# One load queue, a row spread by TensorE, a reordered middle and one pipeline per pair of runs in a macaron block with a routed FFN

## The chip, the cores and the metric

The kernel runs on one core of one Trainium2 chip. The metric is the device time in microseconds (us) of one execution; a kernel's time is the median of its runs. Below, TensorE is also called PE, VectorE DVE, ScalarE ACT, GpSimd POOL and SyncE SP, as the profile does.

## The reference

Three residual layers on 4096 tokens (8 sequences of 512) of width 128:

```python
x = x + 0.5 * ffn(layernorm(x))      # routed FFN, first time
x = x + mixer(layernorm(x))
x = x + 0.5 * ffn(layernorm(x))      # the same weights, second time

def ffn(x):                          # 8 experts, hidden width 512, two experts per token
    logits = x @ Wr.T + br
    weights = softmax(top_k(logits, 2))
    z = x + sum over the two experts e: weight_e * (gelu(x @ W1[e].T + b1[e]) @ W2[e].T + b2[e])
    return layernorm(z) * ln_w + ln_b

def mixer(x):
    x1 = x @ w1.T + b                # then a depthwise conv of 3 taps along the sequence
    u = silu(conv(x1))
    h_t = h_(t-1) * sigmoid(A) + u_t * B          # 16 states per channel, in order of the sequence
    s = sum(h * C) + D_ssm * u
    return (s * silu(x @ v1.T + bv)) @ w2.T + b2
```

## The kernel before

**Tiling.** The tokens form two groups g of 2048, each held as 128 partitions by 16 steps; four steps are a quad. Each group goes through the FFN twice, which makes four runs: r = 0 and 1 are the groups' first FFN, r = 2 and 3 their second. Runs 0 and 1 form the first pair, 2 and 3 the second, and the two mixers lie between the pairs, group 0's ahead of group 1's.

**A run.** A norm is found from the rows' statistics (`measure` L1054, `find_norm` L1065; `apply_norm` on VectorE or ScalarE). TensorE turns the rows quad by quad (`turn_resid` L781 through `turn` L770, as transposes against an identity), ScalarE copies them to SBUF (`turn_rows` L625, L629), TensorE multiplies them by the router's weights, 16 matmuls of 8 columns in fp32 (`logits` L797, line L803; each is two instructions in the profile). VectorE picks the two experts of a token (`choose` L1120), TensorE counts (`ranks` L808), and `place_slots` L1154 gives each token two slots in a DRAM array sorted by expert; an expert's tokens fill whole tiles of 256 slots. `place_owners` L1182 notes whose tile each is, three words of eight tiles; TensorE and VectorE read those as registers, and ScalarE's first gelu of a pair waits for the owners of both runs. The rows are split in a high and a low fp16 part, ScalarE making the high one (`split_high` L616, L622), VectorE the low one (`split_low` L1111, L1117), and GpSimd scatters them with 32 indirect DMAs (`scatter` L502, L514) into the array, which was zeroed before (L396).

**Tiles.** A run has 23 tiles. SyncE loads each with a transposing DMA (L429), four ahead; the first of a pair waits until every scatter DMA of the run has landed. TensorE makes the hidden values (`hidden`, L847 to 849), ScalarE the gelu (L653) and its high part (L657), VectorE the low part (L1268, `split_hidden`), TensorE two tiles later (LAG is 2) the result (`result`, L864 to 868), VectorE takes it with the bias (L1277, `take_result`), and SyncE stores it (L436). The walk over the tiles is `run_tiles` L352, once for each run; at the end of a run the last two results are made and taken before the next run's first tile is begun. When all tiles of a run are stored, GpSimd gathers the results (`gather` L519, L530, 32 indirect DMAs, one semaphore for each quad) and VectorE adds them up, weighted (`collect_pick` L1333, L1338, once for each of the two picks); run 0's and run 2's are collected during the pair's second run, from its tile 6 on (COLLECT_FROM, L364), run 1's in the middle and run 3's at the end.

**Weights.** ScalarE issues the loads of W1 and W2 (2 MB each) and, between them, of W1's last row copied to all 128 partitions (two loads of 1 MB), after x of group 0 has landed. VectorE subtracts the last row from the others (`fold_last_row` L1215, L1220), so that a row whose last element is left out still gives the product, finds the largest value (`find_largest` L1225), and the two engines split the weights in two fp16 parts (`weights_hi` L641, `weights_lo` L1255). The other loads, and the zeroing of the slot arrays, are issued by SyncE (from L379).

**What sets the order.** Every engine follows a program written out by hand, with semaphores between them. TensorE's auxiliary products share a ring of PSUM banks in the order of one list (`aux`, L259 to 276), which TensorE has to follow. `settle` waits for an instruction's end before the next; steps that aren't settled may overlap. The programs that the change touches: SyncE from L378, GpSimd L469, ScalarE L572 (its middle from L702), TensorE L768 (its program from L977), VectorE L1037 (its program from L1406).

## Time and profile before

| | us |
|---|---|
| median of 3 runs | 558.47 (557.06 to 560.02) |
| the profiled execution | 558.02 |
| its span in the profile | 556.0 |
| PE busy | 367.9 (66%) |
| DVE busy | 421.4 (76%) |
| ACT busy | 308.5 (55%) |
| POOL busy | 293.6 (53%) |

The profile takes one execution apart by engine. Busy times are sums over stages with different limits, so no engine is the bound of the whole. Stages in the trace: the start up to TensorE's first tile at 84.15 us, the first pair, the middle with the mixers, the second pair, and the tail with the last gathers. A timeline row gives the start, the duration, engine, line, operation, output and inputs with shapes, a count where equal instructions stand together, and in brackets how long the engine stood idle before and what released it. PEclk is the clock that the chip granted TensorE, as a share of its 2.4 GHz.

### The profile page before, as it was taken

The page shows a single profiled execution, that of the slowest core. Times are in us where ns is not written, and L with a number is a line of the kernel's source. Part 1 is how long each engine was busy: PE and PEld are TensorE (multiplying, and loading weights), DVE is VectorE, ACT ScalarE, POOL GpSimd, SP SyncE. Part 2 cuts the span into 40 slices and gives each one's busy share as a digit, 9 for nine tenths or more (in the row PEclk, how much of TensorE's full clock was granted, in tenths as well). Part 3 has the DMA queues.
Part 4 walks back from the last instruction along what each step waited for, and adds up shares of the span by engine and source line. Part 5 has one row for each costly group of instructions (what it writes and reads, how often), then busy time and mean ns, then how long its engine had stood idle before and what let it go on. Part 6 is the DMA issues. An engine that isn't in the chain of part 4 may idle for free.

```text
span 556.0 us, 12976 instructions
## 1 busy us (share of the span) xinstructions
PE 367.9 (66%) x4133; PEld 343.8 (62%) x4133; DVE 421.4 (76%) x1132; ACT 308.5 (55%) x385; POOL 293.6 (53%) x297
## 2 busy tenths in 40 slices
PE   2570008999899994198838986079998999950000
PEld 2570006999889993198737986059998899940000
DVE  5698973888678998955997578828765588983877
ACT  1443907888598884252426814568886888850000
POOL 3257778883077730787000177777700677408770
PEclk9999999999999998599955998579999999995555
DMA  8954813664456641212000011146544567513221
GB/s 295 423 154 114 306 62 101 141 143 124 97 109 145 154 111 48 52 44 53 6 1 2 9 49 53 48 114 143 145 111 106 97 144 153 122 53 118 70 68 48
DMA packets 96878, 60.26 MB, mean 108 GB/s; under 512 B 63280, under 2 KB 87600, under 8 KB 96048
## 3 DMA queue, kind: packets, MB, share of 16 engines
q1 hardware_dynamic: 88048, 36.34, 26.3%
q0 software_dynamic: 8192, 16.79, 11.5%
q10 hardware_dynamic: 576, 6.29, 2.7%
q8 instruction: 40, 0.66, 0.5%
q14 instruction: 22, 0.18, 0.1%
HBM read 18.46 MB, written 28.87 MB: 85 GB/s over the span
## 4 chain that ended last, share of the span: by engine, by line
PE 45%; DVE 17%; POOL 17%; issue 9%; ACT 6%; DMA 5%; ACTq 1%; DVEq 0%; SPq 0%; POOLq 0%
POOL stage L530 10%; PE z_ps L847 7%; PE z_ps L849 7%; PE y_ps L864 7%; PE z_ps L848 7%; PE y_ps L866 6%; POOL slot_x L514 6%; PE y_ps L868 6%; DVE st L1062 2%; ACT hid L653 2%; DMA slot_y<-tile_y 1%; PE z_ps L803 1%; ACT xn L612 1%; DMA stage<-slot_y,slots 1%; DVE halves L1117 1%
## 5 line engine op out<-in xcount | busy, mean ns | idle before, releaser
L530 POOL DMA_INDIRECT stage<-slot_y,slots x128 | 139.5, 1090 | 133.3 <-issue 79.2
L514 POOL DMA_INDIRECT slot_x<-halves,slots x128 | 146.3, 1143 | 106.4 <-DVE halves L1117 68.3
L653 ACT ACTIVATE hid<-z_ps,scales 128x1024 f32<-128x1024 f32 x92 | 102.3, 1112 | 32.2 <-PE z_ps L849 31.6
L1268 DVE SCALAR_TENSOR_TENSOR split_buf<-hid,scales,split_buf 128x1024 f16<-128x1024 f32 x46 | 59.3, 1290 | 31.9 <-ACT split_buf L657 30.5
L1268 DVE SCALAR_TENSOR_TENSOR turned<-hid,scales,turned 128x1024 f16<-128x1024 f32 x46 | 59.3, 1288 | 31.6 <-ACT turned L657 29.4
L864 PE MATMUL y_ps<-W2T,turned 128*128 x368 | 64.3, 219 | 4.4 <-DVE tile_y L1277 2.7
L864 PE MATMUL y_ps<-W2T,split_buf 128*128 x368 | 64.3, 219 | 4.2 <-DVE tile_y L1277 2.7
L868 PE MATMUL y_ps<-W2T,turned 128*128 x368 | 64.0, 219 | 0.0
L866 PE MATMUL y_ps<-W2T,turned 128*128 x368 | 64.0, 219 | 0.0
L868 PE MATMUL y_ps<-W2T,split_buf 128*128 x368 | 64.0, 219 | 0.0
L866 PE MATMUL y_ps<-W2T,split_buf 128*128 x368 | 64.0, 219 | 0.0
L847 PE MATMUL z_ps<-tile_x,W1T 128*128 128x256 f16 x184 | 51.1, 278 | 14.3 <-DMA tile_x<-slot_x 13.4
L657 ACT ACTIVATE split_buf<-hid,scales 128x1024 f16<-128x1024 f32 x46 | 52.8, 1149 | 4.4 <-PE y_ps L868 0.4
L657 ACT ACTIVATE turned<-hid,scales 128x1024 f16<-128x1024 f32 x46 | 52.8, 1148 | 4.1
L1338 DVE SCALAR_TENSOR_TENSOR xn<-stage,share,xn 128x128 f32<-128x128 f32 x128 | 36.4, 346 | 23.9 <-DMA stage<-slot_y,slots 23.7
L848 PE MATMUL z_ps<-tile_x,W1T 128*128 128x256 f16 x184 | 51.1, 278 | 0.0
L849 PE MATMUL z_ps<-tile_x,W1T 128*128 128x256 f16 x184 | 51.1, 278 | 0.0
L1277 DVE SCALAR_TENSOR_TENSOR tile_y<-y_ps,scales,vec 128x256 f32<-128x256 f32 x92 | 43.7, 478 | 3.7 <-DMA slot_y<-tile_y 3.1
L864 PEld LDWEIGHTS y_ps<-W2T,turned 128*128 128x128 f16 x368 | 35.9, 98 | 6.0 <-issue 5.5
L612 ACT ACTIVATE xn<-resid,shift,rstd 128x128 f32<-128x128 f32 (+1 forms) x76 | 30.2, 480 | 16.9 <-DVE shift L1087 16.9
L864 PEld LDWEIGHTS y_ps<-W2T,split_buf 128*128 128x128 f16 x368 | 35.9, 98 | 5.8 <-issue 5.3
L866 PEld LDWEIGHTS y_ps<-W2T,turned 128*128 128x128 f16 x368 | 35.9, 98 | 0.6
(244 smaller groups left out, 953.7 us busy)
## 6 DMA issues: line engine op xcount, KB each, us to landing
slot_y<-tile_y SPq DMA_DIRECT2D x92, 128.0 KB
slot_x<-tile_y SPq DMA_DIRECT2D x2, 2816.0 KB, 16.6
resid<-in_x SPq DMA_DIRECT2D x8, 256.0 KB, 13.5
stage<-in_W1T ACTq DMA_DIRECT2D x1, 2048.0 KB, 11.5
stage<-in_W2T ACTq DMA_DIRECT2D x1, 2048.0 KB, 20.8
slot_x<-halves,slots POOLq DMA_INDIRECT x128, 2.2
stage<-slot_y,slots POOLq DMA_INDIRECT x128, 2.5
T<-in_W_last ACTq DMA_DIRECT2D x1, 1024.0 KB, 14.3
```

Of the source, the lines that this page charges most:

```text
L514: pool.indirect_dma_start(out=slot_x[g], in_=halves[:, g, j, :], in_offset=None, out_offset=bass.IndirectOffsetOnAxis(ap=slots[:, g, k, j: ...
L530: pool.indirect_dma_start(out=stage[:, g, k, j, :], out_offset=None, in_=slot_y[g], in_offset=bass.IndirectOffsetOnAxis(ap=slots[:, g, k, ...
L653: nc.scalar.activation(hid[:, half], z_ps[half][:, :, :], ACT.Gelu, scale=INV1).then_inc(gelu_done, 1)
L657: nc.scalar.activation(hid_hi[tile.slot], hid[:, half], ACT.Copy, scale=SH).then_inc(hi_ready, 1)
L847: nc.tensor.matmul(z, w_hi, x_hi, start=True, stop=False)
L848: nc.tensor.matmul(z, w_hi, x_lo, start=False, stop=False)
L849: ins = nc.tensor.matmul(z, w_lo, x_hi, start=False, stop=True)
L864: nc.tensor.matmul(y, hid_hi[tile.slot][:, c, at], w_hi, start=(c == 0 and s == 0), stop=False, skip_group_check=True)
L866: nc.tensor.matmul(y, hid_hi[tile.slot][:, c, at], w_lo, start=False, stop=False, skip_group_check=True)
L868: ins = nc.tensor.matmul(y, hid_lo[tile.slot][:, c, at], w_hi, start=False, stop=(c == FC - 1), skip_group_check=True)
L1268: nc.vector.scalar_tensor_tensor(hid_lo[tile.slot], hid[:, half], SH, hid_hi[tile.slot], ALU.mult, ALU.subtract).then_inc(h_ready, 1)
L1277: nc.vector.scalar_tensor_tensor(tile_y[:, half], y_ps[half][:, 0:2 * D].rearrange("p (s d) -> p s d", s=2), INVY, bias, ALU.mult, ALU.add ...
```

## The change

SyncE issues every load. `ssm_in`, which ScalarE waits for, comes ahead of x, the router's weights and bias and W1's last row (now one row of 16 KB in all) behind it, then the zeroing of group 0's slots, W1, W2, `same_c`, and x of group 1. The last row is spread over the partitions by 8 matmuls of TensorE into PSUM (`spread_last`), two of them ahead of `ranks(0)`, and VectorE subtracts it from there in 8 pieces. GpSimd makes `ones` and the identity first, and at the start ScalarE applies the norm to all four quads instead of sharing them with VectorE; `find_norm` waits for one load less. TensorE turns all four quads before the router's matmuls. Before the turns (7), before each pair behind a wait for the scatter (8 each) and before the first mixer behind a wait for the sum of group 0 (9) it runs matmuls whose result isn't used (`warm_up`).

Both runs of a pair are walked as one pipeline of 46 tiles (`run_pair`): the results of a run's last two tiles are made along with the hidden values of the next run's first two. Collection starts at tile 8 instead of 6 and waits for each pick by itself (one semaphore for a quad's pick). After the second pair the last two results are taken before `find_norm`. `find_norm` gets to the inverse root by one step of a higher order and one Newton step instead of three, with two operations that aren't settled. In the second mixer ScalarE applies the norm of x(2) for two quads at once ahead of the gates, and `ranks(2)` stands ahead of conv(1, 1) instead of behind it.

```diff
-        last_row = [a[:, :, :].rearrange("p a b -> p (a b)") for a in (T, U)]
+        last_row = [a[0:1, :, :].rearrange("p a b -> p (a b)") for a in (T, U)]
...
+            sp.dma_start(ssm_in[:, :], ssm_rows).then_inc(ssm_in_ready, 16)
             for k in range(QUADS):
                 load_x(0, k)
-            sp.dma_start(WrT[:, :], WrT_in).then_inc(small_in, 16)
-            sp.dma_start(ssm_in[:, :], ssm_rows).then_inc(ssm_in_ready, 16)
+            sp.dma_start(WrT[:, :], WrT_in).then_inc(router_in, 16)
             sp.dma_start(br_bc[:, :], br.to_broadcast([P, EXPERTS])).then_inc(small_in, 16)
-            sp.dma_start(same_c[:, :], same_channel).then_inc(ssm_in_ready, 16)
+            for h in range(2):
+                sp.dma_start(last_row[h], W1_last[:, h * W_HALF:(h + 1) * W_HALF]).then_inc(last_in, 16)
...
             zero_slots(0)
+            sp.dma_start(w1_in, W1T_in).then_inc(ffn_in, 16)
+            sp.dma_start(w2_in, W2T_in).then_inc(ffn_in, 16)
+            sp.dma_start(same_c[:, :], same_channel).then_inc(same_in, 16)
             for k in range(QUADS):
                 load_x(1, k)
...
         def _(act):
-            for k in range(QUADS):
-                act.wait_ge(x_in[0][k], 16)
-            act.dma_start(w1_in, W1T_in).then_inc(ffn_in, 16)
-            for h in range(2):
-                act.dma_start(last_row[h], W1_last[:, h * W_HALF:(h + 1) * W_HALF].to_broadcast([P, W_HALF]))\
-                    .then_inc(ffn_in, 16)
-            act.dma_start(w2_in, W2T_in).then_inc(ffn_in, 16)
...
+            def warm_up(count):
+                for _ in range(count):
+                    nc.tensor.matmul(y_ps[1][:, 0:P], ones[:, :], ones[:, :], start=True, stop=True)
+            def spread_last(n):
+                key = ("last", 0, n)
+                wait_bank(pe, key)
+                h, at = divmod(512 * n, W_HALF)
+                nc.tensor.matmul(bank(key), ones[0:1, :], last_row[h][:, at:at + 512], start=True, stop=True)\
+                    .then_inc(aux_full, 1)
...
             def fold_last_row():
-                dve.wait_ge(ffn_in, 16 * 4)
-                for h in range(2):
-                    at = slice(h * W_HALF, (h + 1) * W_HALF)
-                    ins = nc.vector.tensor_tensor(w1_in[0:P - 1, at], w1_in[0:P - 1, at], last_row[h][0:P - 1],
+                dve.wait_ge(ffn_in, 16 * 2)
+                for n in range(LAST_PARTS):
+                    key = ("last", 0, n)
+                    at = slice(512 * n, 512 * n + 512)
+                    wait_unit(dve, key)
+                    ins = nc.vector.tensor_tensor(w1_in[0:P - 1, at], w1_in[0:P - 1, at], bank(key)[0:P - 1],
                                                   ALU.subtract)
...
 # TensorE's program
-            pe.wait_ge(pool_const, 2)
-            pe.wait_ge(small_in, 16 * SMALL_LOADS)
-            centre_sums()
+            pe.wait_ge(ones_ready, 1)
+            warm_up(7)
+            pe.wait_ge(pool_const, 1)
             turn_resid(0, 0)
             turn_resid(0, 1)
+            pe.wait_ge(router_in, 16)
+            centre_sums()
+            turn_resid(0, 2)
+            turn_resid(0, 3)
             pe.wait_ge(centred, 1)
...
+            for k in range(QUADS):
+                logits(0, k)
+            pe.wait_ge(last_in, 16 * 2)
+            for n in range(EARLY_PARTS):
+                spread_last(n)
+            pe.wait_ge(pool_const, 2)
             ranks(0)
+            for n in range(EARLY_PARTS, LAST_PARTS):
+                spread_last(n)
...
-            for g in range(GROUPS):
-                tiles(g)
+            pe.wait_ge(scattered[0], 16 * 2 * STEPS)
+            warm_up(8)
+            tiles(0)
...
+            pe.wait_ge(combined, 1)
+            warm_up(9)
             for k in range(QUADS):
                 turn_normed("aT", 0, ("a", 0), k)
...
+            ranks(2)
             conv(1, 1)
-            ranks(2)
             gate_product(1, 3)
...
 # pairs
-        def run_tiles(eng, r, step):
+        def run_pair(eng, first, step, start_run):
             owned = []
-            for i in range(TILES):
+            for m in range(GROUPS * TILES):
+                r, i = first + m // TILES, m % TILES
+                if i == 0:
+                    start_run(r)
                 if i % WORD_TILES == 0:
-                    owned += tile_experts(eng, r, i)
-                n = r * TILES + i
-                before = (tile_at(n - LAG), owned[i - LAG]) if i >= LAG else None
-                step(i, tile_at(n), owned[i], before)
+                    owned += tile_experts(eng, r, i)[0:min(WORD_TILES, TILES - i)]
+                n = first * TILES + m
+                before = (tile_at(n - LAG), owned[m - LAG]) if m >= LAG else None
+                step(r, i, tile_at(n), owned[m], before)
...
-        COLLECT_FROM = 6
+        COLLECT_FROM = 8
...
+            def tiles(first):
+                rest = run_pair(dve, first, step, start_run)
+                if first == 0:
+                    find_norm(("c", 0), LN_EPS_FFN)
                 for tile, e in rest:
                     take_result(tile, e)
+                if first != 0:
+                    find_norm(("c", 2), LN_EPS_FFN)
...
-                wait_gathered(dve, g, r // GROUPS + 1, [quad])
+                wait_gathered(dve, g, r // GROUPS + 1, [quad], [k])
...
 # find_norm
-                for _ in range(3):
-                    settle(nc.vector.tensor_tensor(t1[:, at], scale, scale, ALU.mult))
-                    settle(nc.vector.tensor_tensor(t1[:, at], t1[:, at], var[:, at], ALU.mult))
-                    settle(nc.vector.scalar_tensor_tensor(scale, t1[:, at], 1.5, scale, ALU.add, ALU.mult))
+                settle(nc.vector.tensor_tensor(t1[:, at], scale, scale, ALU.mult))
+                settle(nc.vector.tensor_tensor(t1[:, at], t1[:, at], var[:, at], ALU.mult))
+                nc.vector.tensor_scalar(var[:, at], var[:, at], 2.25, None, ALU.mult)
+                settle(nc.vector.scalar_tensor_tensor(t1[:, at], t1[:, at], 5.0 / 3.0, t1[:, at], ALU.add, ALU.mult))
+                settle(nc.vector.scalar_tensor_tensor(scale, t1[:, at], 1.25, scale, ALU.add, ALU.mult))
+                settle(nc.vector.tensor_tensor(t1[:, at], scale, scale, ALU.mult))
+                nc.vector.tensor_scalar(scale, scale, 1.5, None, ALU.mult)
+                settle(nc.vector.tensor_tensor(t1[:, at], t1[:, at], var[:, at], ALU.mult))
+                settle(nc.vector.scalar_tensor_tensor(scale, t1[:, at], 1.5, scale, ALU.add, ALU.mult))
...
 # middle, ScalarE
-            silu_gates(1, 0)
-            silu_gates(1, 1)
-            silu_gates(1, 2)
-            apply_norm(("x", 2), 0)
-            split_high(2, 0)
+            for k in (0, 1):
+                apply_norm(("x", 2), k)
+                split_high(2, k)
+            for k in (0, 1, 2):
+                silu_gates(1, k)
+            apply_norm(("x", 2), 2)
+            split_high(2, 2)
             copy_conv(1, 1)
             silu_gates(1, 3)
-            apply_norm(("x", 2), 1)
-            split_high(2, 1)
-            copy_conv(1, 2)
-            apply_norm(("x", 2), 2)
-            split_high(2, 2)
-            copy_conv(1, 0)
             apply_norm(("x", 2), 3)
             split_high(2, 3)
+            copy_conv(1, 2)
+            copy_conv(1, 0)
```

## Rows read from the trace of the kernel before

**Rows 1.** Timeline of the start: start us, us, engine, line, operation, shapes, [idle before <-releaser]

```profile
4.39 1.64 DVE L1062 BATCH_NORM_STATS2 st<-resid 128x6 f32<-128x128 f32 x8 [4.39 <-DMA resid<-in_x]
...
10.45 1.28 ACT L683 ACT_TABLE_LOAD   x1 [10.45 <-issue]
...
21.16 0.29 DVE L1127 TENSOR_TENSOR lg<-z_ps,rstd 128x128 f32<-128x128 f32 x1 [3.99 <-PE z_ps L803]
...
32.54 1.34 POOL L514 DMA_INDIRECT slot_x<-halves,slots  x1 [15.33 <-DVE halves L1117]
```

**Rows 2.** Timeline where the first pair of runs starts.

```profile
78.38 0.16 DVE L1196 CAST owners<-owners_f 1x3 int32<-1x3 f32 x1
...
80.85 2.60 SPq L429 DMA_TRANSPOSE tile_x<-slot_x  x2
...
84.15 0.39 PE L847 MATMUL z_ps<-tile_x,W1T 128*128 128x256 f16 x1 [13.40 <-DMA tile_x<-slot_x]
...
86.99 1.28 ACT L653 ACT_TABLE_LOAD   x1 [17.79 <-PE z_ps L849]
```

**Rows 3.** Timeline, TensorE: groups of router matmuls at the start and between the mixers.

```profile
17.63 3.42 PE L803 MATMUL z_ps<-WrT,hid 128*128 128x8 f32 x16
...
276.99 0.96 PE L803 MATMUL z_ps<-WrT,hid 128*128 128x8 f32 x8
```

**Rows 4.** Timeline, ScalarE: gelu of tiles 22 (last of run 0), 26 and 27.

```profile
145.29 1.11 ACT L653 ACTIVATE hid<-z_ps,scales 128x1024 f32<-128x1024 f32 x1 [0.30 <-PE z_ps L849]
...
159.49 1.11 ACT L653 ACTIVATE hid<-z_ps,scales 128x1024 f32<-128x1024 f32 x1
...
162.14 1.11 ACT L653 ACTIVATE hid<-z_ps,scales 128x1024 f32<-128x1024 f32 x1 [0.30 <-PE z_ps L849]
```

**Rows 5.** Timeline of the middle, between the two pairs of runs.

```profile
255.58 2.31 DVE L1338 SCALAR_TENSOR_TENSOR xn<-stage,share,xn 128x128 f32<-128x128 f32 x8 [6.77 <-DMA stage<-slot_y,slots]
...
300.81 0.27 ACT L597 ACTIVATE turned<-y_ps 128x124 f32<-128x124 f32 x1
...
304.89 1.64 ACT L612 ACTIVATE xn<-resid,shift,rstd 128x128 f32<-128x128 f32 x4
...
311.24 0.69 DVE L1117 TENSOR_TENSOR halves<-xn,halves 128x508 f16<-128x508 f32 x1 [3.33 <-ACT halves L622]
...
360.11 0.16 DVE L1196 CAST owners<-owners_f 1x3 int32<-1x3 f32 x1
```

**Rows 6.** Windows: PE, PEld, DVE, ACT, POOL busy us (instructions); PEclk; DMA; GB/s.

```profile
20.00:31.00 11.00, 2.08 (x9) 1.89 (x9) 8.75 (x30) 4.32 (x10) 0.00 (x0) 1.00 1.01 414
...
234.40:238.20 3.80, 3.76 (x18) 3.56 (x19) 3.73 (x16) 3.56 (x9) 3.19 (x3) 0.50 0.20 52
...
238.30:242.00 3.70, 3.70 (x35) 3.70 (x35) 2.33 (x2) 3.54 (x6) 3.09 (x3) 1.00 0.09 22
```

**Rows 7.** Timeline: two stretches in which VectorE and GpSimd work together.

```profile
35.26 2.27 DVE L1220 TENSOR_TENSOR stage<-stage,T 127x2048 f32<-127x2048 f32 x1
...
35.45 5.12 POOL L514 DMA_INDIRECT slot_x<-halves,slots  x1 [0.30 <-issue]
...
258.83 1.22 DVE L1381 TENSOR_TENSOR_SCAN states<-chunk_decay,y_ps 128x512 f32<-128x512 f32 x1
...
259.27 0.94 POOL L530 DMA_INDIRECT stage<-slot_y,slots  x1 [0.30 <-issue]
```

**Rows 8.** DMA issues of line L396, the zeroing of a slot array, two issues.

```profile
DMA to landing us min/median/max: 10.6/16.6/22.5
```

**Rows 9.** Timeline of the end: last pair, then the last collection.

```profile
493.31 0.22 PE L864 MATMUL y_ps<-W2T,turned 128*128 x1 [1.03 <-DVE tile_y L1277]
...
494.48 0.18 DVE L1084 TENSOR_TENSOR t<-rstd 128x16 f32<-128x16 f32 x1
...
496.85 0.88 DVE L1277 SCALAR_TENSOR_TENSOR tile_y<-y_ps,scales,vec 128x256 f32<-128x256 f32 x2 [0.32 <-DVE shift L1087]
...
544.31 2.31 DVE L1338 SCALAR_TENSOR_TENSOR xn<-stage,share,xn 128x128 f32<-128x128 f32 x8 [0.79 <-DMA stage<-slot_y,slots]
```

134 lines of the change are left out of this document (67 added, 67 removed).

## Prediction

> **What bounds the kernel now.** I read the chain of waits first. It runs through five stages: the start, the first pair of runs, the middle with the two mixers, the second pair, the tail. In each I then asked the timeline what ends last.
>
> Start: ScalarE issues the weight loads until 10.45 us; it also copies the turned rows for the router, so the logits are late, and VectorE stands idle 3.99 us before it reads them at 21.16 [rows 1]. From the logits it makes the slots, and GpSimd's first scatter DMA starts at 32.54 [rows 1]. Undisturbed, such a DMA takes 0.96 us and 0.30 of issue, 40.5 for the 32 of a run. SyncE's transposing load waits for all of them (80.85), TensorE for the load (84.15), ScalarE for the first tile (86.99) [rows 2]. The clock column says 1.00 for this stretch, but it has no record before its first change; 16 router instructions take 3.42 us here, 0.214 each, and 8 take 0.96, 0.12 each, between the mixers [rows 3]. So I take TensorE to be at 1.2 GHz up to the first tiles.
>
> Pairs: one gelu follows another after 2.65 us (159.49 to 162.14) with a wait for TensorE in front, but across the run boundary four tiles take 14.20 us (145.29 to 159.49) [rows 4]. TensorE is the bound, and the boundary drains it.
>
> Middle: the scatter of run 2 ends last again. Its slots wait for VectorE's split of the second quads, and that for ScalarE (3.33 us idle before 311.24) [rows 5]. Tail: 32 gathers, which start when the last tile is stored, then the last quad's collection and norm.
>
> **The change part by part.** All times are of the profiled execution, 558.02 us with a span of 556.0, 0.45 under the median of 558.47.
>
> 1. Start, logits. ScalarE no longer issues loads. What it waits for is issued first, where x's first quad stands now, which is there at 4.39; a table load of 1.28 follows [rows 1], so it is free by about 6. x comes one issue (0.45 us) later: the first turn starts at about 4.9. TensorE turns four quads; a stretch of 18 instructions that are nearly all turns takes 3.76 us at 1.2 GHz [rows 6], which makes 3.4 for 16, and 4.3 with the sums of the router's rows and the hand-overs. Then 32 router instructions follow. Low clock: 4.9 + 4.3 + 32 x 0.214 = 16.1, with the hand-over 16.4. Full clock: the turns end at about 8, and 32 x 0.12 = 3.8 make it 12.1. choose also needs find_norm: 8 stats take 1.64 [rows 1], 16 take 3.3, centring and find_norm about 3.6 more, so it is there at 11.8 by estimate. The seven warm-up matmuls give TensorE work right up to the turns. I take 13.0, nearer to the full clock, since a clock that rises during the turns still finds nearly all router instructions. VectorE's work from there to the scatter keeps its length (21.16 to 32.54): scatter at 24.4, **8.2 us earlier** (4.8 to 9.1). The two early spreads stand on TensorE ahead of ranks(0) while VectorE is in choose for over 5 us; they cost nothing, and 1 to 2 us if that cover went.
>
> Whether a warm-up followed by turns raises the clock is open. In the middle the clock was granted at 0.50 while TensorE turned without a gap, and at 1.00 in the stretch right behind [rows 6]: work that was nearly all turns came before a rise. The Trainium skill ("TensorE: Matmul & The Clock Gate", Part 4) says that transposes do not engage the full clock. By that rule the start would stay at 1.2 GHz and the whole be 530.7 us, which is the first rival below; the trace's rows do not agree with it.
>
> 2. Start, scatter. The third scatter DMA takes 5.12 us, not 0.96, just while VectorE subtracts W1's last row with both inputs in SBUF (2.27 us, twice) [rows 7]. In the change one input lies in PSUM. An operation of that kind, the scan at 258.83, leaves the gather beside it at 0.94 [rows 7]. So **4.2 us** come off (0 if the stall has another cause; no more than 4.2). The new form, 8 subtractions of 512 columns at about 0.7, is 1.2 us longer on VectorE.
>
> 3. Loads. SyncE now has 7.2 MB behind x: the zeros, W1, W2, and then x of group 1. At the 414 GB/s of 20 to 31 us [rows 6] W2 is there at about 6.9 + 17.4 = 24.3; at the slowest comparable rate, 2.8 MB of zeros in 10.6 us [rows 8], at 33.4. I take 26, nearer to the first, which is of the same loads. VectorE comes to the subtraction at about 27.2 (8.2 earlier), so nothing waits. From there to owners(1), on which ScalarE's first gelu waits, it is 6 us ahead of now: 78.4 [rows 2] becomes 72.3, against a first tile through TensorE at 74. The cover is thin: W2 after 29 costs its delay in full, at 33.4 some 4.5 us. The zeros, which landed 22.5 us after their issue beside ScalarE's queue and 10.6 the second time [rows 8], have to land by 24.4; they do at 15.6, and at 27.6 (by the longer row) it would cost 3.2. Queued behind W2 on SyncE are x(1) and the scan's constants; x(1) is wanted from 28 on, the constants only in the pair. The one-row loads, the memset order on GpSimd and the new semaphores move nothing that is waited for.
>
> 4. Warm-up before each pair. TensorE waits for the scatter and then runs 8 matmuls while the tile loads for 3.3 us (80.85 to 84.15) [rows 2]; behind that wait stand only the tiles. The first tile now takes 2.84 us up to the gelu's table load (84.15 to 86.99) [rows 2], at 1.2 GHz; less a hand-over of 0.28 that is 2.56 of matmuls, and half of it, 1.28, is the most that the full clock can give. If the warm-up itself runs low it takes about 3.5 us, and can delay the tile by 0.2. I take **0.6 each, 1.2** (-0.4 to 2.6).
>
> 5. One pipeline. Four tiles across the boundary take 4 x 2.65 = 10.6 instead of 14.2 [rows 4]: **3.6 each, 7.2**. The next run's loads are prefetched already, and the gathers that start there have their picks collected two tiles later and one at a time. VectorE's work for a tile with a pick goes above 2.65 us for two tiles in four and below it in the next two; TensorE has two tiles of slack.
>
> 6. Middle. The last measure now falls in the last step, so find_norm and the last stores come 0.65 us later after the first pair, and the gathers with them. Waiting for one pick instead of two gives half of its 2.31 us back, 1.15, where VectorE now stands 6.77 us before 255.58 [rows 5]. find_norm's ten last operations, from 494.48 to 0.32 before 496.85, take 0.205 each [rows 9], each settled before the next; two of the nine steps now need no settling, at half of that, so it is 0.2 shorter, twice on the way to a(1). Together ScalarE ends its aT copies 1.1 earlier (0.4 of it from steps so settled in the norms between): at 300.0 instead of 301.1 (300.81 + 0.27) [rows 5]. There it now takes two quads of x(2) at once, 2.2 us each (1.64 [rows 5] and the split behind it), and the second split on VectorE starts at 304.5 instead of 311.24: **6.7 earlier** (5.0 if the upstream 1.1 is lost and 0.6 more; 7.4 where choose ends). ranks(2), moved ahead of a conv of 2.7 us, is ready by then. The gates wait 4.4 us longer on ScalarE, but the convs on TensorE end the mixer's input as before, and VectorE comes to the scans 3 us earlier: owners(3) goes from 360.11 [rows 5] to about 357, just before the first gelu of the pair wants it at 358. The nine warm-up matmuls end when a(0) is there; the scans wait for the gathers anyway, so I give them nothing.
>
> 7. End. find_norm no longer stands before the last two stores. They were taken from 496.85 on, 0.88 for both, so the last at 497.3; its y is ready by 494.9, since its matmuls start at 493.31 and the 24 of them end 1.5 later [rows 9]. With a hand-over of 0.1 that is **2.3**. At the last quad one pick is already in when the last gather lands (544.31) [rows 9]: half of 2.31, 1.15, and find_norm 0.2: **1.4**.
>
> Sum: 8.2 + 4.2 + 1.2 + 7.2 + 6.7 + 2.3 + 1.4 = 31.2. 558.0 - 31.2 = 526.8, and on the median **527.3 us**. The bounds: least 4.8 + 0 - 0.4 + 7.0 + 5.0 + 2.0 + 1.0 = 19.4 (539.1), most 9.1 + 4.2 + 2.6 + 7.2 + 7.4 + 2.4 + 1.5 = 34.4 (524.1).
>
> **The rivals.**
> - The clock stays low at the start (16.4 instead of 13.0): 530.7. For it: no row up to 84 us shows a router matmul at 0.12, though turns stood between them [rows 3]. Against: none of these had a stretch of other matmuls right ahead, and the clock rose behind turns in the middle [rows 6]. This is where the rule of the Trainium skill's clock-gate page leads.
> - The scatter's stall comes not from the two SBUF inputs: 4.2 back, 531.5. For it: SyncE's tiny transfers for the scan run at the same time. Against: [rows 7].
> - The middle gives less: the gates that ScalarE puts off hold the mixer up, owners(3) stays at 360.1 and the gelu waits for it; that costs 2, or 4 if the convs slip too: 529 to 531.
> - Slower than before: one queue carries everything, and W2 lands late. Each microsecond after 29 counts in full. The other parts give 18.8 from the first gelu on, plus nothing ahead of it, so the first gelu may be 18 us later than now, W2 at 60: 7.2 MB at 136 GB/s. At 100 GB/s W2 is there at 79 and the whole takes 577 us. For it: a queue's order is kept, and W1 waits behind the zeros. Against: 414 GB/s [rows 6].
>
> **How the numbers follow.** Forecast (all terms near their values, 523 to 530): 0.55. Low clock 0.15, stall 0.1, middle 0.1, two of these at once (533 to 540) 0.06, slower 0.02, and no gain worth the name 0.02. The predicted time is the forecast's. The range reaches from 521, somewhat under the most that the bounds give (524.1), to 540, the least (539.1) with 1 us over. What a measurement here can tell from no change is 0.5%, 2.8 us; faster by more than that are all cases but the last two: 0.96.
>
> **What would show it.** Right: the scatter's first DMA at 24 to 25 and its third near 1 us; router matmuls at 0.12; the first tile at 71 to 73; gelus 2.65 apart through tile 26; the scatter of run 2 starting 6.7 us sooner after the first pair's last gelu than now; the last gather's landing followed by four operations of collection. Wrong: a wait for W2 in front of the subtraction, a first gelu that waits for owners, or gaps before gelus beyond tile 23.

## The result, and the profile after

The changed kernel takes **532.76 us** (median of 4 runs, 530.93 to 533.57) against 558.45: a ratio of 0.954, with a 95% interval of 0.952 to 0.957. That is 25.7 us off, where 31.2 were forecast. The profiled execution took 533.57 with a span of 531.9; the sum below is made between the two spans, 556.0 - 531.9 = 24.1.

The start first. The rows are of the timeline of the changed kernel: TensorE's warm-up, turns and router, VectorE's first use of the logits, GpSimd's first DMA, one beside the subtraction of the last row, and that subtraction.

```profile
1.07 3.36 PE L825 MATMUL y_ps<-ones 128*128 128x128 f32 x14 [1.07 <-POOL ones L493]
...
5.13 1.94 PE L778 MATMUL aux_ps<-ident,resid 128*128 128x128 f32 x8 [0.70 <-DMA resid<-in_x]
...
9.39 6.83 PE L808 MATMUL z_ps<-WrT,hid 128*128 128x8 f32 x32
...
16.37 0.29 DVE L1162 TENSOR_TENSOR lg<-z_ps,rstd 128x128 f32<-128x128 f32 x1 [3.70 <-PE z_ps L808]
...
27.80 1.34 POOL L528 DMA_INDIRECT slot_x<-halves,slots  x1 [18.08 <-DVE halves L1152]
...
33.24 0.96 POOL L528 DMA_INDIRECT slot_x<-halves,slots  x1 [0.31 <-issue]
...
32.33 2.47 DVE L1257 TENSOR_TENSOR stage<-stage,z_ps 127x512 f32<-127x512 f32 x4
```

32 router instructions take 6.83 us, 0.213 each, as in [rows 3]: the clock is still at 1.2 GHz, the logits are read at 16.37 instead of 21.16 [rows 1], and not at 13.0. The scatter starts at 27.80 instead of 32.54. The DMA beside the subtraction now takes 0.96 (5.12 in [rows 7]).

Where the pairs start, SyncE's first load, TensorE's first tile, and in the second pair also TensorE's warm-ups (eight, in 16 instructions), VectorE's owners(3) and ScalarE's start of the first gelu (its table load):

```profile
71.27 1.30 SPq L443 DMA_TRANSPOSE tile_x<-slot_x  x1
...
74.78 0.28 PE L865 MATMUL z_ps<-tile_x,W1T 128*128 128x256 f16 x1
...
340.11 1.19 SPq L443 DMA_TRANSPOSE decay<-slot_x  x1
...
340.23 3.75 PE L825 MATMUL y_ps<-ones 128*128 128x128 f32 x16 [3.37 <-DMA slot_x<-halves,slots]
...
344.33 0.28 PE L865 MATMUL z_ps<-decay,W1T 128*128 128x256 f16 x1 [0.34 <-DMA decay<-slot_x]
...
345.38 0.16 DVE L1231 CAST owners<-owners_f 1x3 int32<-1x3 f32 x1
...
345.97 1.28 ACT L659 ACT_TABLE_LOAD   x1 [6.10 <-PE z_ps L867]
```

The first pair's first tile begins at 74.78 instead of 84.15 [rows 2], at 0.11 us a matmul (the next begins at 74.90) and so at the full clock. In the second pair the tile begins 4.22 us after SyncE's load was issued, 3.51 in the first (74.78 - 71.27). Most of the 4.22 us are the warm-ups themselves: at the low clock they take 3.75 us and end at 343.98, and behind them TensorE waits another 0.34 for the load. VectorE has owners(3) at 345.54, 0.43 ahead of the gelu.

The seam between the runs of the first pair, on ScalarE (gelu of tiles 26 and 27), TensorE, and SyncE's queue of loads (L443) and stores (L450):

```profile
145.26 1.11 ACT L659 ACTIVATE hid<-z_ps,scales 128x1024 f32<-128x1024 f32 x1 [0.29 <-PE z_ps L867]
...
149.02 1.11 ACT L659 ACTIVATE hid<-z_ps,scales 128x1024 f32<-128x1024 f32 x1 [1.41 <-PE z_ps L867]
...
147.50 0.28 PE L865 MATMUL z_ps<-readout,W1T 128*128 128x256 f16 x1 [0.94 <-DMA readout<-slot_x]
...
136.74 1.19 SPq L443 DMA_TRANSPOSE decay<-slot_x  x1
...
138.76 5.66 SPq L450 DMA_DIRECT2D slot_y<-tile_y  x3
...
144.46 1.19 SPq L443 DMA_TRANSPOSE readout<-slot_x  x1
```

From tile 22 to 26 the pitch is 2.65 us throughout. Tile 27 comes 1.1 us late, and TensorE waits for its load: SyncE issued none between 137.9 and 144.46.

The end, on VectorE and GpSimd:

```profile
472.87 0.48 DVE L1314 SCALAR_TENSOR_TENSOR tile_y<-y_ps,scales,vec 128x256 f32<-128x256 f32 x1 [0.66 <-DMA slot_y<-tile_y]
...
475.92 0.94 POOL L544 DMA_INDIRECT stage<-slot_y,slots  x1 [18.21 <-issue]
...
478.47 3.38 POOL L544 DMA_INDIRECT stage<-slot_y,slots  x1 [0.30 <-issue]
...
478.55 2.49 DVE L1395 TENSOR_TENSOR xn<-xn,vec 128x512 f32<-128x512 f32 x4
...
517.83 1.39 POOL L544 DMA_INDIRECT stage<-slot_y,slots  x1 [0.30 <-issue]
...
521.54 1.14 DVE L1378 SCALAR_TENSOR_TENSOR xn<-stage,share,xn 128x128 f32<-128x128 f32 x4 [1.85 <-DMA stage<-slot_y,slots]
```

One gather takes 3.38 us beside VectorE's scaling, and the last quad's last pick is there 3.71 us after its gather was begun.

By stages, from starts in the timelines (us; "gather" and "scatter" are the first of 32 DMAs, a tile is TensorE's first matmul of it, the landing is where VectorE can collect):

| stage | before | after | forecast gain | gain |
|---|---|---|---|---|
| to the scatter of run 0 | 32.54 | 27.80 | 8.2 | 4.74 |
| scatter to SyncE's first load | 48.31 | 43.47 | 4.2 | 4.84 |
| first load to first tile, both pairs | 3.30 + 3.16 | 3.51 + 4.22 | | -1.27 |
| tile 0 to 3, both pairs | 9.28 + 9.52 | 8.02 + 8.24 | 1.2 with the row above | 2.54 |
| tile 22 to 27 and the same in the second pair | 16.86 + 16.80 | 14.35 + 14.22 | 7.2 | 5.09 |
| last tile of pair 1 to the scatter of run 2 | 108.28 | 101.70 | 6.7 | 6.58 |
| that scatter to SyncE's first load | 43.45 | 43.20 | 0 | 0.25 |
| last tile to the last gathers | 12.83 | 11.08 | 2.3 | 1.75 |
| the 32 gathers, first to last start | 41.33 | 41.91 | 0 | -0.58 |
| last gather's start to its landing | 2.56 | 3.71 | 0 | -1.15 |
| landing to the end | 11.70 | 10.31 | 1.4 | 1.39 |

The gains add up to 24.2. So 3.4 us of the forecast are missing at the logits, 2.1 at the seams and 2.3 at the end.

### The profile page after: what moved, and what is told of

Its sections match the earlier page's. It is cut to its first block, busy times and chain, and to the rows that moved or that the text cites. A ratio compares the mean times of both kernels' runs of the same rounds, so it can differ in the third digit from the quotient of the medians.

```text
span 531.9 us, 13160 instructions
## 1 busy us (share of the span) xinstructions
PE 386.2 (73%) x4213; PEld 356.4 (67%) x4213; DVE 416.0 (78%) x1130; ACT 312.8 (59%) x393; POOL 281.5 (53%) x297
## 3 DMA queue, kind: packets, MB, share of 16 engines
q0 software_dynamic: 8192, 16.79, 12.4%
## 4 chain that ended last, share of the span: by engine, by line
PE 45%; DVE 19%; POOL 16%; issue 9%; DMA 6%; ACT 4%; SPq 0%; DVEq 0%; ACTq 0%; POOLq 0%
POOL stage L544 10%; PE z_ps L865 7%; PE z_ps L866 7%; PE y_ps L882 7%; PE z_ps L867 7%; PE y_ps L884 7%; PE y_ps L886 7%; POOL slot_x L528 6%; DVE st L1092 2%; DMA stage<-slot_y,slots 2%; ACT xn L618 1%; PE z_ps L808 1%; DVE xn L1378 1%; DMA slot_y<-tile_y 1%; DVE halves L1152 1%
## 5 line engine op out<-in xcount | busy, mean ns | idle before, releaser
L544 POOL DMA_INDIRECT stage<-slot_y,slots x128 | 131.8, 1030 | 129.3 <-issue 76.6
L528 POOL DMA_INDIRECT slot_x<-halves,slots x128 | 141.7, 1107 | 106.6 <-DVE halves L1152 67.8
L865 PE MATMUL z_ps<-tile_x,W1T 128*128 128x256 f16 x184 | 50.2, 273 | 2.4 <-ACT hid L659 1.6
L867 PE MATMUL z_ps<-tile_x,W1T 128*128 128x256 f16 x184 | 50.2, 273 | 0.0
L866 PE MATMUL z_ps<-tile_x,W1T 128*128 128x256 f16 x184 | 50.1, 273 | 0.0
L618 ACT ACTIVATE xn<-resid,shift,rstd 128x128 f32<-128x128 f32 (+1 forms) x84 | 33.6, 481 | 18.4 <-DVE shift L1122 18.4
L882 PEld LDWEIGHTS y_ps<-W2T,turned 128*128 128x128 f16 x368 | 36.0, 98 | 3.5 <-issue 3.0
L882 PEld LDWEIGHTS y_ps<-W2T,split_buf 128*128 128x128 f16 x368 | 36.0, 98 | 3.3 <-issue 2.8
L884 PEld LDWEIGHTS y_ps<-W2T,split_buf 128*128 128x128 f16 x368 | 36.0, 98 | 0.5
```

Of the source, the lines that this page charges most:

```text
L528: pool.indirect_dma_start(out=slot_x[g], in_=halves[:, g, j, :], in_offset=None, out_offset=bass.IndirectOffsetOnAxis(ap=slots[:, g, k, j: ...
L544: pool.indirect_dma_start(out=stage[:, g, k, j, :], out_offset=None, in_=slot_y[g], in_offset=bass.IndirectOffsetOnAxis(ap=slots[:, g, k, ...
L865: nc.tensor.matmul(z, w_hi, x_hi, start=True, stop=False)
L866: nc.tensor.matmul(z, w_hi, x_lo, start=False, stop=False)
L867: ins = nc.tensor.matmul(z, w_lo, x_hi, start=False, stop=True)
L882: nc.tensor.matmul(y, hid_hi[tile.slot][:, c, at], w_hi, start=(c == 0 and s == 0), stop=False, skip_group_check=True)
```

## The experiments

All are edits of the changed kernel, timed against the kernel before on the same chip. The time of one program varies by 3 us and more between executions (530.93 to 533.57 for the changed kernel), and the traces differ in when the clock is granted, so stages are compared in the traces, and the medians beside them. Each column of the table is one execution; the last row has the medians.

| stage | after | no warm-up | one walk | steady start | tail from PSUM | middle undone | store held | all | all, 12 warm-ups |
|---|---|---|---|---|---|---|---|---|---|
| logits read at | 16.37 | 16.11 | 15.72 | 11.92 | 16.32 | 13.60 | 16.49 | 12.22 | 13.87 |
| scatter of run 0 to tile 0 | 46.99 | 47.84 | 48.03 | 48.37 | 47.16 | 48.34 | 48.12 | 47.00 | 48.33 |
| tile 0 to 3 | 8.02 | 9.28 | 8.38 | 9.29 | 8.24 | 8.51 | 8.51 | 8.06 | 8.69 |
| seam (22 to 27) | 14.35 | 14.36 | 13.25 | 14.22 | 14.20 | 14.33 | 14.21 | 13.25 | 13.25 |
| last tile to scatter of run 2 | 101.70 | 101.72 | 101.73 | 101.64 | 101.60 | 105.55 | 101.19 | 101.35 | 101.86 |
| that to the second pair's first tile | 47.42 | 45.97 | 47.37 | 47.44 | 47.31 | 49.26 | 47.54 | 45.99 | 48.57 |
| tile 46 to 49 | 8.24 | 9.50 | 9.04 | 9.01 | 8.56 | 8.24 | 9.60 | 12.49 | 8.54 |
| 32 gathers at the end | 41.91 | 41.86 | 41.59 | 41.85 | 38.88 | 41.66 | 41.62 | 38.99 | 38.89 |
| last gather to second pick's collection | 3.72 | 3.89 | 3.70 | 3.52 | 3.56 | 3.62 | 2.74 | 2.54 | 2.67 |
| span | 531.9 | 533.7 | 531.0 | 530.4 | 528.9 | 536.2 | 533.1 | 524.3 | 526.9 |
| median of the runs | 532.76 | 534.2 | 531.76 | 531.74 | 530.56 | 538.97 | 532.71 | 526.55 | 526.39 |

**The clock at the start.** Two runs ask for it. The first takes all warm-ups away:

```diff
-                for _ in range(count):
+                for _ in range(0):
```

> The changed kernel (532.8 us) without any warm-up matmul; the waits ahead of them stay. Theory: the warm-ups raise the clock only where regular matmuls run right up to the work that counts, that is before each pair. Then both first tiles go back to half speed, 1.25 us each later, the start stays as it is (its router matmuls are at 0.21 us with the warm-up already), and the middle does not move: 534.5 to 535.3 us. Rival 1: the warm-ups do nothing, since the first tile's own matmuls bring the clock up soon enough: 532.5 to 533. Rival 2: the warm-up before the second pair is what made the first transposing load there take 4.2 us instead of 3.2: then that load is back at 3.2 and the sum is only +1.4, 534.2.

534.2 us (ratio 0.958, 0.954 to 0.961). The logits were read at 16.11, in the changed kernel's trace at 16.37: there the seven warm-ups at the start gave nothing. Both pairs' first three tiles lost 1.26. The second pair's first tile came 2.77 us after its load instead of 4.22:

```profile
344.77 0.39 PE L865 MATMUL z_ps<-decay,W1T 128*128 128x256 f16 x1 [6.02 <-DMA decay<-slot_x]
```

So warm-ups are worth 1.26 in each pair, but eight of them cost 1.45 in the second: the sum is near zero there. The time is Rival 2's, and the load does come later with the warm-ups. But 1.10 of the 1.45 would be lost with a prompt load too, since the warm-ups end only 3.87 us after the load's issue; the late load adds the wait of 0.34 behind them.

The second run makes the start steady:

```diff
-        aux = units(0, ("xT", (0, 1))) + [("centre",)] + units(0, ("xT", (2, 3))) + [("logits", 0)]
+        aux = units(0, ("xT", ALL)) + [("centre",), ("logits", 0)]
...
-            warm_up(7)
+            warm_up(9)
             pe.wait_ge(pool_const, 1)
-            turn_resid(0, 0)
-            turn_resid(0, 1)
+            for k in range(QUADS):
+                turn_resid(0, k)
             pe.wait_ge(router_in, 16)
             centre_sums()
-            turn_resid(0, 2)
-            turn_resid(0, 3)
...
-            measure(("x", 0), 0, 1, 2)
+            measure(("x", 0), 0, 1, 2, 3)
...
-            measure(("x", 0), 3)
```

> The changed kernel with nine warm-up matmuls at the start instead of seven, so that they reach up to the first turn, and with the sums of the router's rows behind all four turns instead of between them. Theory: in the changed kernel TensorE stood still for 0.70 us between warm-up and turns, and for another 0.1 to 0.4 around the sums of the router's rows, and that kept the clock at 1.2 GHz; turns themselves do raise it (it was granted 1.00 at 37.02 us, right behind 3.5 us of turns). Without the gaps the router's instructions take 0.12 us instead of 0.21, the logits are there at 12.5 to 13.5 instead of 16.4, and the scatter of run 0 starts 3 to 3.8 us earlier: 529 to 530 us. Rival (turns do not raise the clock, or not in time): router instructions stay at 0.21, the logits come 0 to 0.5 later: 532.5 to 533.3.

The timeline of its start, and a window of it (columns as in [rows 6]):

```profile
1.06 4.21 PE L825 MATMUL y_ps<-ones 128*128 128x128 f32 x18 [1.06 <-POOL ones L493]
...
5.07 1.51 PE L778 MATMUL aux_ps<-ident,resid 128*128 128x128 f32 x8
...
8.04 3.74 PE L808 MATMUL z_ps<-WrT,hid 128*128 128x8 f32 x32 [0.46 <-DVEq L1246]
...
11.92 0.29 DVE L1160 TENSOR_TENSOR lg<-z_ps,rstd 128x128 f32<-128x128 f32 x1
...
6.05:12.80 6.75, 6.29 (x50) 5.68 (x49) 5.76 (x34) 3.27 (x8) 3.29 (x9) 1.00 1.05 399
```

The router's instructions take 0.117 us at a granted clock of 1.00, and the logits are read at 11.92, 4.45 earlier: the theory's mechanism. In the whole only 1.0 us came of it (531.74; ratio 0.953, 0.951 to 0.956): in this execution the scatter took 1.4 longer beside the splitting of the weights, the clock came up only behind the first pair's first tile, 1.3, and later in the second pair, 0.8. That the earlier start is the cause of these losses isn't shown: in the table a scatter of 48.12 us also goes with late logits (16.49, the held store) and one of 47.00 with early ones (12.22, all together).

The windows of the run with one walk, which has the changed kernel's start, show what the seven did:

```profile
4.25:7.60 3.35, 1.97 (x14) 1.38 (x14) 2.48 (x13) 1.20 (x2) 2.86 (x12) 1.00 1.02 366
...
7.65:15.60 7.95, 7.95 (x40) 7.92 (x38) 4.01 (x26) 4.62 (x11) 1.68 (x6) 0.50 1.03 362
```

The clock was granted at 4.22, right behind the warm-up, and taken back at 7.63; in between TensorE had turns with pauses. In six executions with this start the logits were read at 13.60, 13.96, 15.72, 16.32, 16.37 and 16.49; in five with the steady one (the runs below that contain it included) at 11.92, 12.22, 12.59, 13.87 and 14.08. So the steady start is earlier, but it doesn't always keep the clock: in its last two executions the clock was granted at 6.75 and 6.63 and taken back at 10.16 and 10.05, while TensorE was at the router's matmuls without a pause.

**The seam.** SyncE's loads and stores in one walk over the pair's 46 tiles:

```diff
-            for r in range(RUNS):
-                g = r % GROUPS
-                if g == 0:
-                    start_run(r)
...
-                for i in range(TILES + LAG):
-                    if i + RING < TILES:
-                        load_tile(r, i + RING)
...
+            for first in range(0, RUNS, GROUPS):
+                start_run(first)
+                for i in range(RING):
+                    load_tile(first, i)
+                for m in range(GROUPS * TILES + LAG):
+                    n = m + RING
+                    if n < GROUPS * TILES:
+                        if n == TILES:
+                            start_run(first + 1)
+                        load_tile(first + n // TILES, n % TILES)
+                    if m >= LAG:
+                        store_tile(first + (m - LAG) // TILES, (m - LAG) % TILES)
```

> The changed kernel with SyncE's loads and stores of a pair in one walk over 46 tiles, as the other engines' programs have it; nothing else. Theory: the 3.75 us between the hidden matmuls of tiles 26 and 27 (and 3.62 between 72 and 73) is SyncE's doing: at the end of a run it stores the last two tiles before it issues the load of the next run's fifth tile, which comes two tiles (5.3 us) late. With one walk the pitch there is 2.65 and each pair is 1.0 to 1.1 us shorter: 530.6 to 530.8 us. Rival: TensorE waits there for something that is tied to the seam itself (the second run's scatter, or the gathers that begin at that time and share the queues): the gap stays, 532.5 to 533.

```profile
142.14 0.36 SPq L450 DMA_DIRECT2D slot_y<-tile_y  x1
...
142.54 1.53 SPq L443 DMA_TRANSPOSE tile_x<-slot_x  x1
...
146.00 1.11 ACT L656 ACTIVATE hid<-z_ps,scales 128x1024 f32<-128x1024 f32 x1 [0.29 <-PE z_ps L864]
...
148.65 1.11 ACT L656 ACTIVATE hid<-z_ps,scales 128x1024 f32<-128x1024 f32 x1 [0.29 <-PE z_ps L864]
```

Loads and stores alternate, gelus stay 2.65 apart, and both seams take 13.25 = 5 x 2.65: 1.10 and 0.97 less, as the theory has it. The median, 531.76 (ratio 0.951, 0.948 to 0.955), moved by 1.0, within what the clock moves.

**The stall of an indirect DMA.** One more operation of the old form behind the new subtraction:

```diff
             fold_last_row()
+            nc.vector.tensor_tensor(V[:, :, :].rearrange("p a b -> p (a b)"), w1_in[:, 0:W_HALF], w2_in[:, 0:W_HALF],
+                                    ALU.subtract)
             find_largest()
```

> The changed kernel with one more operation on VectorE behind the subtraction of the last row: 2048 columns, both inputs in SBUF, the shape that the subtraction had before (2.27 us); its result isn't used. Theory: such an operation holds up the indirect DMA that GpSimd issues beside it until it ends, and that was the 5.12 us of before. One scatter DMA of run 0 takes 1.9 to 3.3 us instead of 0.96, and as all 32 are on the path the first tile starts 0.9 to 2.3 us later: 533.7 to 535.1 us. VectorE itself is 2.3 later at owners(1) (76.1), still just ahead of the first gelu's table load. Rival: the 5.12 came from something else that the change moved away (SyncE's small transfers for the scan, the larger loads): every scatter DMA beside the new operation stays at 0.95 to 1.0 and the time at 532.5 to 533.

```profile
33.03 2.29 DVE L1460 TENSOR_TENSOR V<-stage 128x2048 f32<-128x2048 f32 x1
...
33.37 2.79 POOL L528 DMA_INDIRECT slot_x<-halves,slots  x1 [0.30 <-issue]
...
32.11 0.96 POOL L528 DMA_INDIRECT slot_x<-halves,slots  x1 [0.31 <-issue]
```

The DMA that begins beside it takes 2.79 and ends 0.84 after it; the one ahead of it, beside the subtraction from PSUM, 0.96. The time is 535.04 (ratio 0.958, 0.951 to 0.964). Of the 3.66 us by which the scatter to tile 0 grew, 1.83 are this DMA; others beside the splitting of the weights, which has two inputs in SBUF as well, account for 1.5 (1.51 and twice 2.02, where the changed kernel had 1.12 and once 2.02).

If so, the tail must gain from PSUM too:

```diff
-            scale_rows(("c", 2), 0, 1, 2, 3)
-            add_rows(0, 0, 1, 2, 3)
+            scale_and_add(("c", 2), 0, 1, 2, 3)
...
+                    scaled = banks[2 + quad].rearrange("p (j d) -> p j d", d=D)
+                    ins = nc.vector.tensor_tensor(scaled, xn[:, g, 4 * quad:4 * quad + 4],
+                                                  w_ps.unsqueeze(1).to_broadcast([P, 4, D]), ALU.mult)
...
+                    ins = nc.vector.tensor_tensor(resid[:, g, at], resid[:, g, at],
+                                                  banks[2 + quad].rearrange("p (j d) -> p j d", d=D), ALU.add)
...
-                scale_rows(("c", 3, k), k)
-                add_rows(1, k)
+                scale_and_add(("c", 3, k), k)
```

> The changed kernel with the last two scalings and sums (of the norm behind the second pair, and of each quad at the end) taking one of their two inputs from PSUM, at the same length; one copy of 0.2 us is added. Theory: an operation of VectorE with both inputs in SBUF holds up the indirect DMA that GpSimd issues beside it; in the changed kernel one gather takes 3.38 us beside such operations at 478.47 and the last one 1.39. From PSUM all gathers take 0.95, the 32 of them end 2.4 to 2.8 earlier, and the last landing is no longer late: 529.8 to 530.4 us. Rival: the gathers are slow there because the stores of the last tiles and of the output use the same DMA engines: nothing moves, 532.5 to 533.

```profile
478.66 0.95 POOL L544 DMA_INDIRECT stage<-slot_y,slots  x1 [0.30 <-issue]
...
478.97 2.48 DVE L1568 TENSOR_TENSOR z_ps<-xn,aux_ps 128x512 f32<-128x512 f32 x4
```

VectorE's operations are as long as before, and the gather beside them takes 0.95. The 32 gathers take 38.88 instead of 41.91, 3.0 less: 530.56 us (ratio 0.950, 0.948 to 0.953). That the last landing would be earlier too was wrong: 3.56 against 3.72.

**The last landing.** SyncE holds one output store:

```diff
                 sp.wait_ge(x_final, n + 1)
+                if n == 3:
+                    wait_gathered(sp, 1, 2, [QUADS - 1])
```

> The changed kernel in which SyncE holds the output store of the last but one quad until the last gather has landed. In the changed kernel this store is issued at 518.48 us, while the last gather is under way; that gather lands 3.6 us after its start, 2.5 in the kernel before, where the store came behind it. Theory: the two share the DMA engines, and the gather lands 0.7 to 1.1 earlier when the store waits: 531.7 to 532.1 us. Rival: the last gather is late for another reason (GpSimd's own 1.39 us beside VectorE): it lands as late as now, 532.5 to 533.

```profile
522.80 1.14 DVE L1380 SCALAR_TENSOR_TENSOR xn<-stage,share,xn 128x128 f32<-128x128 f32 x4 [1.14 <-DMA stage<-slot_y,slots]
```

The second pick is collected 2.74 us after the last gather's start instead of 3.72: 1.0 less, as the theory has it. In the eight traces without the hold it is 3.43 to 3.89, in the five with it 2.54 to 2.74. The rival is out: with the tail from PSUM the last gather itself was short (0.95), and its pick was collected as late as before (3.56). The median did not show the gain (532.71; ratio 0.953, 0.948 to 0.958); in the profiled execution tile 46 to 49 took 9.60.

**The middle.** The order of before, on ScalarE and for the ranks:

```diff
-            for k in (0, 1):
-                apply_norm(("x", 2), k)
-                split_high(2, k)
-            for k in (0, 1, 2):
-                silu_gates(1, k)
+            silu_gates(1, 0)
+            silu_gates(1, 1)
+            silu_gates(1, 2)
+            apply_norm(("x", 2), 0)
+            split_high(2, 0)
...
-            ranks(2)
             conv(1, 1)
+            ranks(2)
```

> The changed kernel with the middle's order of before in two places: ScalarE applies the norm of x(2) quad by quad between the gates, and the ranks of run 2 stand behind conv(1, 1). Theory: this order was the wait of before (3.33 us ahead of the second split), and holds 5.5 to 5.8 us of the gain: the scatter of run 2 starts 107.3 us after the last tile of the first pair is begun instead of 101.7, 538 to 539 us. Rival: most of the middle's gain comes from what lies ahead of it (each pick collected by itself, the warm-ups ahead of a(0), the shorter norm): then no more than 2 us are lost, 533 to 535.

```profile
294.36 0.69 DVE L1154 TENSOR_TENSOR halves<-xn,halves 128x508 f16<-128x508 f32 x1 [3.33 <-ACT halves L628]
```

The 3.33 us of waiting are back, to the hundredth [rows 5]. The scatter starts 3.85 later, not 5.6, and the second pair's first tile 5.69 (154.81 instead of 149.12 behind the first pair's last): 538.97 us (ratio 0.967, 0.962 to 0.973). That 5.69 and the median agree with the theory is in part luck. Of the 5.69, 1.32 arose in the scatter, where no DMA waits for rows (each starts 0.30 behind the one before) but two take 1.47 and 3.03 us beside VectorE (in the changed kernel one takes 2.44), and 0.53 at the tile's load. And the 3.85 is too small for the order alone, since the clock came up earlier in this execution, at 282.59, 88.33 us behind the first pair's last tile instead of 94.40. The gates' first 16 matmuls, for which ScalarE waits in the order of before, ran at the full clock (first row), and at the low one in the changed kernel (second):

```profile
284.63 1.95 PE L921 MATMUL aux_ps<-projT,turned 128*128 128x128 f32 x16
...
286.03 3.62 PE L919 MATMUL aux_ps<-projT,turned 128*128 128x128 f32 x16
```

The traces of the kernels before and after, with these matmuls mostly at the low clock in both, are the fairer pair: the second split starts 6.67 us earlier behind the first pair's last tile (102.91 and 96.24), of which 0.92 are there when ScalarE ends its aT copies. That leaves 5.75 for the order, most of the middle's gain, as forecast.

**Who issues the weights.** ScalarE again:

```diff
-            sp.dma_start(w1_in, W1T_in).then_inc(ffn_in, 16)
-            sp.dma_start(w2_in, W2T_in).then_inc(ffn_in, 16)
...
         def _(act):
+            for k in range(QUADS):
+                act.wait_ge(x_in[0][k], 16)
+            act.dma_start(w1_in, W1T_in).then_inc(ffn_in, 16)
+            act.dma_start(w2_in, W2T_in).then_inc(ffn_in, 16)
```

> The changed kernel with the loads of W1 and W2 issued by ScalarE again, once x of group 0 has landed, as before; the last row stays one row on SyncE. Theory: ScalarE is busy issuing to about 9.6, its table load and first copies come 5 us later than now, the router's matmuls follow the copies and the logits are there at 18.5 to 19.5 instead of 16.4: 534.9 to 536 us. Rival: the router's matmuls at the low clock end at 16.2 whoever issues, because TensorE and not ScalarE sets their pace; and a second queue brings the weights sooner: 532 to 533.

```profile
8.86 1.28 ACT L691 ACT_TABLE_LOAD   x1 [8.86 <-issue]
...
10.99 5.70 PE L810 MATMUL z_ps<-WrT,hid 128*128 128x8 f32 x32 [2.36 <-ACT hid L637]
```

536.01 us (ratio 0.960, 0.956 to 0.964). TensorE waits 2.36 us for ScalarE's copies and starts the router at 10.99 instead of 9.39. The logits were read at 16.83 and not at 18.5, since the clock was up in that execution (0.178 an instruction on the mean); the executions of the changed start with the clock up for a while were at 13.60 and 13.96, 3 us earlier. Against the changed kernel's own trace (16.37) that is 0.46 us; 2.15 of the 2.6 us by which the span grew lie in the scatter up to tile 0 (49.14 instead of 46.99), where three DMAs beside the splitting took 2.0 us instead of one. W2 was there 1.1 us sooner (its sum starts at 24.83 instead of 25.90), which nothing waited for. So the wait for ScalarE is shown, but the 3.25 us between the medians are not shown to come from it.

**All together**: the edits of the walk, the steady start, the tail from PSUM and the held store, and five warm-ups before the second pair:

```diff
-            warm_up(8)
+            warm_up(5)
```

> The changed kernel with what the runs before pointed to, together: loads and stores of a pair in one walk (seams 1.1 shorter each), nine warm-ups and the router's sums behind the turns (logits at 11.9 instead of 16.4, or instead of 13.6 to 16.4 over the executions seen), the last scalings from PSUM (gathers 3.0 shorter), the held store (1.0), and five warm-ups instead of eight before the second pair, where the tile was loaded in 2.8 us and eight held it up for 1.4. Theory: the stages follow one another, so the gains add: 2.1 + 3.0 + 1.0 + 1.2 + 2 to 4 = 9.3 to 11.3 off 532.8: 521.5 to 523.5 us. Rival: an earlier start is given back in the scatter (its DMAs beside the splitting of the weights) and by a first tile at the low clock, as in the run with the steady start, where 4.4 us at the logits left 1.0 in the whole: 525 to 526.5.

526.55 us (ratio 0.943, 0.941 to 0.946), 6.2 less than the changed kernel; the rival's size. The parts are all there up to the second pair (47.00, 8.06, 13.25, 45.99 in the table). Then:

```profile
341.88 1.28 ACT L658 ACT_TABLE_LOAD   x1 [5.55 <-DVE owners L1228]
...
344.73 0.39 PE L864 MATMUL z_ps<-tile_x,W1T 128*128 128x256 f16 x1 [3.28 <-ACT hid L658]
...
343.50:350.30 6.80, 5.57 (x39) 4.69 (x40) 2.82 (x3) 6.24 (x6) 5.58 (x5) 0.50 0.20 56
```

The gelu waits for owners(3), and the 12.49 us of tile 46 to 49 eat 4.3 of the gain. VectorE's chain behind the second mixer, which in the changed kernel was done 0.43 us ahead of the gelu (345.54 and 345.97), sets the second pair's start now. In part that may be this execution's: owners(3) comes 151.82 us behind the first pair's last tile, against 150.33 in the changed kernel and 150.49 in the last run below, and the clock was at 1.2 GHz from 285.48 to 288.89, in the second mixer. While TensorE stood still for 3.28 us, the clock was taken back.

On top of that, the bias of the last projection by TensorE, to shorten that chain:

```diff
                 wait_bank(pe, key)
+                nc.tensor.matmul(bank(key).rearrange("p (i d) -> p i d", i=4), ones[0:1, :],
+                                 vec[0:1, VEC_W2B, :].unsqueeze(1).to_broadcast([1, 4, D]), start=True, stop=False,
+                                 skip_group_check=True)
...
-            add_out_bias(0)
...
-            add_out_bias(1)
```

> The kernel with all of these, and in the mixers the bias of the last projection added by TensorE (one row spread into the bank ahead of the projection) instead of by VectorE in one operation of 2.29 us with both inputs in SBUF. Theory: that operation held up one gather of run 1 (2.85 us instead of 0.95), for whose last quads VectorE waits ahead of the scans, and one scatter DMA of run 2 (2.44 instead of 0.96). Without it the scans start 1.5 to 1.9 earlier and the first tile of the second pair another 1.4: 3 to 3.3 us less than the kernel with all of these alone. Rival: TensorE sets the mixers' end, the four more matmuls of 512 columns per mixer stand in its way there, and no more than 1.5 us come off.

```profile
323.12 2.07 PE L960 MATMUL aux_ps<-vec,ones 1*128 1x512 f32 x2
...
325.12 2.08 PE L965 MATMUL aux_ps<-projT,turned 128*128 128x128 f32 x8
```

Slower than the kernel without it, in its two shortest executions too: 529.88 and 536.18 us against 526.55 (a ratio of 0.955, 0.948 to 0.961, to the kernel before); the median of all six is 539.24. The rows are of the longest, 543.41, so they show how it can go and not by how much in the others. At the low clock one row of 512 columns costs TensorE 2.07 us, four times per mixer, on the path to owners(3), and the projections behind it went at the low clock too (2.08, where the changed kernel has 1.06). The gathers and the scatter beside VectorE were as short as the theory has it, but they were no longer what was waited for.

And on top of this one, warm-ups that begin before the last four scatter DMAs are issued (`nearly` is raised by GpSimd there; TensorE waits for it instead of all 32):

```diff
+                            if g == 0 and (quad, k, j) == (QUADS - 1, 1, STEPS - 4):
+                                pool.sem_inc(nearly, 1)
...
-            pe.wait_ge(scattered[0], 16 * 2 * STEPS)
-            warm_up(8)
+            pe.wait_ge(nearly, 1)
+            warm_up(18)
...
-            pe.wait_ge(scattered[0], 16 * 2 * STEPS * 2)
-            warm_up(5)
+            pe.wait_ge(nearly, 2)
+            warm_up(12)
```

> The kernel of the run before with the warm-up of both pairs begun when GpSimd has issued all but three of the scatter's DMAs, instead of when the last has landed: 18 matmuls before the first pair, 12 before the second. Theory: the clock is granted a few microseconds after TensorE has begun to work without a pause, at an instant that differs between executions; begun 5 us earlier it is there before the first tile in every execution, so that the first three tiles take 8.0 to 8.3 us in both pairs instead of 8.3 to 9.6: 0.5 to 2 us less. Rival: the warm-ups end too soon, or late, and the clock falls back or the tile waits for them: no gain, or up to 1.5 us more.

530.25 us (ratio 0.951, 0.948 to 0.955), 3.7 more than the kernel with all together, where VectorE adds the bias. The first three tiles took 8.02 in the first pair and 8.50 in the second. The warm-up was early only in the first pair, where it began 4.3 us ahead of the load (64.14 and 68.46). In the second TensorE came to it behind ranks(3), 3.6 us after the load (336.95 and 333.35), and the first tile began 8.85 us after the load, right behind the warm-ups: the rival's case. What an early warm-up is worth by itself was not measured.

Last, the kernel with all together, and more warm-ups in the second pair:

```diff
-            warm_up(5)
+            warm_up(12)
```

> The kernel with all of these (without the bias by TensorE), with twelve warm-ups instead of five before the second pair. In that kernel the first gelu of the second pair waits for owners(3), which VectorE finishes at 341.8 us, while TensorE has the first two tiles done at 341.5 and then stands still for 3.28 us; the clock, granted at 340.09, is taken back at 343.50, and the first three tiles take 12.49 us. Theory: owners(3) now sets the second pair's start, so that a first tile 3.4 us later costs nothing; TensorE works on until the gelu and keeps the clock: the third and fourth tile are back at full speed, 1 to 1.5 us less, 525.0 to 525.6 us, with the wait for owners in front of the first gelu as before. Rival: the first tile is on the path after all: it begins 3.4 us later and the time goes up by as much, 528 to 530.

```profile
338.81 5.46 PE L824 MATMUL y_ps<-ones 128*128 128x128 f32 x24 [3.45 <-DMA slot_x<-halves,slots]
```

526.39 us (ratio 0.943, 0.940 to 0.945), as with five. Tile 46 to 49 took 8.54, but the first tile began 5.37 us after its load, right behind the warm-ups, and the gelu waited for TensorE (345.99) 1.9 behind owners(3) (344.12). From the first pair's last tile to this gelu it was 152.36, with five 151.89, in the changed kernel 150.76: with twelve the first tile comes too late, with five the next three go at the low clock. Both versions are 6.2 us or more below the changed kernel, and 4.0 or more below the best single edit (530.56).

## Why the prediction was right, and where its steps were off

The direction, the place of most gains and the range held; the size of three terms didn't. Of the 31.2 us forecast 24.2 are in the spans. The first rival (530.7) accounts for half of what is missing; the shortfalls at the seams and at the end were in no rival, and the range held because it was wide, not because they were foreseen.

1. *Logits, 8.2 forecast, 4.7 measured.* The step that failed is "I take 13.0, nearer to the full clock". The rest of it was right or near: ScalarE's copies begin at 6.25, the turns at 5.13, find_norm ends at 12.4 (11.8 by the estimate), and 16.4 for the low clock is what the profiled execution had (16.37). The warm-up did raise the clock in some executions, but it was taken back before the router was through. That is the first rival's mechanism in the main, 3.4 us, though for another reason than the Trainium skill's ("TensorE: Matmul & The Clock Gate", Part 4, which says that transposes do not engage the full clock). The trace does not agree with that sentence: in the kernel before, TensorE came out of a pause into 16 turns, 3.5 us of them without a gap, and the clock was granted at 238.25, 0.28 us after the first other matmuls (the last row) had begun:

```profile
234.44 1.09 PE L773 MATMUL y_ps<-ident,xn 128*128 128x128 f32 x4 [18.84 <-DVE xn L1099]
...
237.12 1.06 PE L773 MATMUL z_ps<-ident,xn 128*128 128x128 f32 x4
...
237.97 2.98 PE L899 MATMUL z_ps<-projT,turned 128*128 128x128 f32 x24
```

With the changed kernel's start a pause of 0.70 us lay between warm-up and turns, and the sums between the turns; with neither (the steady start) the clock stayed at 1.00 through the router in that run's trace, a pause of 0.46 us ahead of the router notwithstanding. Which of the two matters was not taken apart, and they can't be all: two later executions with the steady start lost the clock within the router (13.87 and 14.08), and for group 1 it was granted at 37.02 and withdrawn at 40.43, while TensorE was never idle:

```profile
37.00:40.50 3.50, 3.50 (x33) 3.50 (x33) 3.50 (x5) 0.60 (x1) 2.86 (x3) 0.99 0.42 79
...
36.93 3.72 PE L808 MATMUL z_ps<-WrT,hid 128*128 128x8 f32 x32
```

2. *The stall, 4.2 forecast, 4.84 measured.* The mechanism was right; the fold's DMA gave 4.16 and shorter DMAs beside the splitting of the weights (1.12 and 2.02 us instead of 1.76 and 2.02) nearly all of the rest. The Trainium skill ("SBUF — State Buffer", Who interferes with whom) says that an operation of VectorE with two SBUF inputs contends with one of GpSimd that reads SBUF, since its second input comes through an interface they share. The run with the added operation agrees (2.79 against 0.96).

3. *Loads at nothing.* Right: the sum of W2 starts at 25.90, where 26 was forecast, and the subtraction at 30.53 waits for nothing. The slower-than-before rival had no part.

4. *Warm-ups, 1.2 forecast, 1.27 measured*, by two errors that cancel: 1.26 and 1.28 gained, the upper bound, and 0.21 and 1.06 lost in front of the first tiles. The step that was off is the loss, bounded at 0.2: it set the 3.5 us of warm-ups at the low clock against the first pair's 3.3 us of loading, and the second pair's 3.16 was not looked at. There the warm-ups took 3.75, and a wait of 0.34 for the load came on top.

5. *Seams, 7.2 forecast, 5.1 measured.* The step that failed is "the next run's loads are prefetched already". The first four are. SyncE's loop, which the change leaves alone, issues two stores and no load at a run's end, so the fifth is two tiles late. One walk took the rest back.

6. *Middle, 6.7 forecast, 6.6 measured* (0.92 upstream where 1.1 was expected, 5.75 by the order). The cover was thinner than forecast: owners(3) moved 1.6 us against the pair's last tile, not 3, and is 0.43 ahead of the gelu instead of 1.

7. *End, 3.7 forecast, 1.4 measured.* The collection and norm gave 1.39, as forecast. The last take waits 0.66 us for the store of the tile two before it, so 1.75 came instead of 2.3. The gathers lost 0.6 and their landing 1.15, which the forecast had at nothing. It had the mechanism of the first in its own step 2, and did not ask which other operations of this form stand beside GpSimd once stages shift.

What stays open: why the first load of the second pair lets TensorE wait even behind eight warm-ups (0.34 us, 1.18 in the run with the middle undone), when without them the tile could begin 2.77 us after the load. The profile has a transfer of instructions in that stretch with the warm-ups and none without, but with five of them it has one too, and there the tile began after 3.01 with no wait for the load.

## What to carry to other kernels

A walk that is made one on three engines has to be made one on the engine that feeds them: compare the order of every queue across a seam, those that the change doesn't touch above all. A mechanism that explains one stall is to be looked for at every place where the same two engines meet after the shift, and a forecast of the clock belongs in the range with both ends, since it differs between executions of one program. Warm-ups are work on the engine that they warm: at the low clock eight took 3.75 us, so they delay what stands behind them as soon as the wait that they fill is shorter. When stages are taken off a path one after another, the next chain (owners(3) here, 0.43 us behind) takes over, and parts that each gain alone no longer add.

## What the runs showed of the hardware

- With the same instructions at the start, the clock was granted at 4.22, 6.11 and 6.15 us in three executions and not seen at all before 37 us in others; the logits moved between 13.60 and 16.49 with it.
- The clock was withdrawn at 40.43 although TensorE had been busy with the router from 36.93 on, and it was granted at 238.25 after a pause of 18.84 us, 3.5 us of turns and 0.28 of other matmuls.
- An indirect DMA of GpSimd can be held by VectorE operations that read two SBUF inputs until they end, and ends 0.82 to 0.84 us after them: it took 5.12 us beside 4.47 of such operations, 3.38 beside 2.49 and 2.79 beside 2.29, against 0.94 to 0.96 beside operations with one SBUF input. Not every such operation holds one: beside the eight that split the weights, one to three DMAs took 2.0 us and most 0.96.
- With an output store of 256 KB issued while the last gather is under way, its pick is collected 3.43 to 3.89 us after the gather's start (eight traces), with the store held back 2.54 to 2.74 (five).
- With eight warm-ups ahead of the second pair (3.75 us at the low clock) the first tile begins 4.22 us after its load, with twelve (5.46) 5.37, without any 2.77.
